# Moved attention and norm steps, split evacuations, and identity transposes placed in TensorE's waits

## The edit

A helper `keep_busy` transposes the identity into a PSUM bank that is free, a fixed number of times; nothing reads the result. Calls stand in the prologue of each layer (9, 20 and 9; ahead of them 40 more in layer 3 only), at the end of layer 3 (12, 28, 14), and in the three later stages (6 to 100 in a place). In turn 0 TensorE does the attention product, the transposes to tokens and those back after steps 1, 3 and 7, not 2, 6 and 9; the ScalarE gelus, the GpSimd power and the rounding of V move with them. In the last turn of a layer the second norm's transposes stand after steps 4 and 9, not 1 and 6. The evacuation of the first norm writes both rounded halves first, then both full values; the first product waits for the rounded ones alone (`xh_s`), and VectorE makes the low rest a chunk at a time.

```diff
--- before.py
+++ after.py
@@ -141,6 +141,12 @@
     return mm
+
+
+def keep_busy(pe, ps, bank, ident, count):
+
+    for _ in range(count):
+        pe.transpose(ps[:, bank, 0:P], ident[:], ident[:])
 
@@ -396,7 +402,7 @@
                   "xa_h_s xa_l_s k_mm v_mm q_mm neg_k neg_q pos_k elu_k elu_q q_read minus_s kk_s kv_done q_done tot_s warm_s "
-                  "den_s rec_s v_s v_h_s v_l_s wo_mm g1_s g2_s y1_s tr_a st_a ag_a var_a rs_a nm_a back_a evac_a x_l_s "
+                  "den_s rec_s v_s v_h_s v_l_s wo_mm g1_s g2_s y1_s tr_a st_a ag_a var_a rs_a nm_a back_a xh_s evac_a x_l_s "
                   "w1_mm h_s h_l_s w2_mm f2_s y2_s tr_b st_b ag_b var_b rs_b nm_b back_b evac_b")
@@ -450,7 +456,7 @@
                 return None
-            return {4: (s["evac_a"], g_of(L, 0)), 0: (s["h_s"], FC * g_of(L, 0)), 2: (s["f2_s"], g_of(L, 0)), 6: (s["evac_b"], g_of(L, 0))}[bank]
+            return {4: (s["evac_a"], KC * g_of(L, 0)), 0: (s["h_s"], FC * g_of(L, 0)), 2: (s["f2_s"], g_of(L, 0)), 6: (s["evac_b"], g_of(L, 0))}[bank]
 
@@ -491,12 +497,16 @@
 
-            return {0: (2, 6, 9), 1: (2, 5, 7)}.get(j, (0, 4, 6))
+            return {0: (1, 3, 7), 1: (2, 5, 7)}.get(j, (0, 4, 6))
+
+        def last_norm_steps(j):
+
+            return (4, 9, 5) if j == END else (1, 6, 2)
 
...
             n = len(tiles(L))
-            steps = {0: [(2, 0, 4)], 1: [(2, 1, 1), (3, 0, 5), (3, 1, 7)]}.get(j, [(j + 2, 0, 3), (j + 2, 1, 7)])
+            steps = {0: [(2, 0, 3)], 1: [(2, 1, 1), (3, 0, 5), (3, 1, 7)]}.get(j, [(j + 2, 0, 3), (j + 2, 1, 7)])
             return [x for x in steps if x[0] < n]
@@ -572,17 +582,15 @@
                 for n in range(FC):
-                    if n == 2 and norm is not None:
+                    if n == last_norm_steps(j)[2] and norm is not None:
                         norm_b(L, norm)
-                    if n == (5 if j == 1 else 4) and attn is not None and j > 0:
+                    if n == {0: 5, 1: 5}.get(j, 4) and attn is not None:
                         norm_a(L, attn)
...
                             v_low(L, t, c)
-                if j == 0:
-                    norm_a(L, attn)
                 if j == NL - 2 and L < LAYERS - 1:
@@ -694,9 +702,10 @@
                 for c in range(KC):
-                    act.activation(x_h[:, r, c, 0:w], ps[:, 4 + c, 0:w], ACT.Identity, bias=vec(L, "ln1_b", c), scale=vec(L, "ln1_s", c))
-                    e = act.activation(x1[:, r, c, 0:w], ps[:, 4 + c, 0:w], ACT.Identity, bias=vec(L, "ln1_b", c), scale=vec(L, "ln1_s", c))
-                e.then_inc(s["evac_a"], 1)
+                    e = act.activation(x_h[:, r, c, 0:w], ps[:, 4 + c, 0:w], ACT.Identity, bias=vec(L, "ln1_b", c), scale=vec(L, "ln1_s", c))
+                e.then_inc(s["xh_s"], 1)
+                for c in range(KC):
+                    act.activation(x1[:, r, c, 0:w], ps[:, 4 + c, 0:w], ACT.Identity, bias=vec(L, "ln1_b", c), scale=vec(L, "ln1_s", c)).then_inc(s["evac_a"], 1)
 
@@ -740,7 +749,7 @@
                     hidden(n)
-                    if n == {0: 2, 1: 3}.get(j, 1) and attn is not None:
+                    if n == {0: 1, 1: 3}.get(j, 1) and attn is not None:
                         gelus_a(L, attn)
@@ -817,7 +826,7 @@
 
-                wait(pe, s["evac_a"], g)
+                wait(pe, s["evac_a"], KC * g)
                 for c in range(KC):
@@ -836,9 +845,17 @@
                 pe.wait_ge(s["tot_s"], L + 1)
+                if fill(L):
+                    pe.wait_ge(*read_of(L, "q", fill(L)[0]))
+                else:
+                    pe.wait_ge(s["evac_b"], g_of(L, 0))
+                    keep_busy(pe, ps, 6, ident, 40)
                 product_a(L, 0)
+                keep_busy(pe, ps, 6, ident, 9)
                 tokens_a(L, 0)
+                keep_busy(pe, ps, 6, ident, 20)
                 channels_a(L, 0)
+                keep_busy(pe, ps, 6, ident, 9)
 
@@ -847,14 +864,14 @@
                     if n == 0:
-                        pe.wait_ge(s["evac_a"], g + 1)
+                        pe.wait_ge(s["xh_s"], g + 1)
                         if ffn == 0 and fill(L):
...
                     products(pe, ps[:, n % R_BANK, 0:w], [(*wpair(W_1, k, FF, n), x_h[:, r, k, 0:w], x_l[:, r, k, 0:w]) for k in range(KC)],
-                             between=(lambda: pe.wait_ge(s["x_l_s"], g + 1)) if n == 0 else None).then_inc(s["w1_mm"], 1)
+                             between=(lambda: pe.wait_ge(s["x_l_s"], KC * (g + 1))) if n == 0 else None).then_inc(s["w1_mm"], 1)
 
@@ -878,9 +895,9 @@
                         second_product(n - 2)
-                    if n == 1 and norm is not None:
+                    if n == last_norm_steps(j)[0] and norm is not None:
                         tokens_b(L, norm)
-                    if n == 6 and norm is not None:
+                    if n == last_norm_steps(j)[1] and norm is not None:
                         channels_b(L, norm)
@@ -896,8 +913,11 @@
                     turn(L, j)
+            keep_busy(pe, ps, 4, ident, 12)
             tokens_b(LAYERS - 1, len(WINDOW_TILES) - 1)
+            keep_busy(pe, ps, 4, ident, 28)
             channels_b(LAYERS - 1, len(WINDOW_TILES) - 1)
+            keep_busy(pe, ps, 4, ident, 14)
 
@@ -1021,8 +1041,9 @@
                 w, r = tiles(L)[t][1], t % 2
-                dve.wait_ge(s["evac_a"], g_of(L, t) + 1)
-                dve.tensor_tensor(x_l[:, r, :, 0:w], x1[:, r, :, 0:w], x_h[:, r, :, 0:w].bitcast(F32), ALU.subtract).then_inc(s["x_l_s"], 1)
+                for c in range(KC):
+                    dve.wait_ge(s["evac_a"], KC * g_of(L, t) + c + 1)
+                    dve.tensor_tensor(x_l[:, r, c, 0:w], x1[:, r, c, 0:w], x_h[:, r, c, 0:w].bitcast(F32), ALU.subtract).then_inc(s["x_l_s"], 1)
 
@@ -1465,7 +1486,9 @@
             tokens(A)
+            keep_busy(pe, ps, 0, ident, 22)
             channels(A)
+            keep_busy(pe, ps, 0, ident, 15)
             pe.wait_ge(s["wg_s"], 1)
@@ -1492,6 +1515,7 @@
                 second_product(q)
+            keep_busy(pe, ps, 7, ident, 16)
 
@@ -1764,8 +1788,10 @@
             to_tokens(pe, ps, 0, x, T, ident).then_inc(s["tr"], 1)
+            keep_busy(pe, ps, 6, ident, 30)
             pe.wait_ge(s["nm"], 1)
             to_channels(pe, ps, 2, yn, T, ident).then_inc(s["ch"], 1)
+            keep_busy(pe, ps, 6, ident, 22)
             pe.wait_ge(s["xs"], KC)
@@ -1776,6 +1802,7 @@
 
+            keep_busy(pe, ps, 2, ident, 100)
             pe.wait_ge(s["v_s"], 1)
@@ -1805,11 +1832,14 @@
             mm.then_inc(s["out_mm"], 1)
+            keep_busy(pe, ps, 6, ident, 24)
             pe.wait_ge(s["on_s"], 1)
...
 
+            keep_busy(pe, ps, 0, ident, 12)
             pe.wait_ge(s["oh_s"], KC)
             project(4, GLA_O, o_h, o_l, s["ol_s"]).then_inc(s["y_mm"], 1)
+            keep_busy(pe, ps, 0, ident, 12)
 
@@ -2005,8 +2035,10 @@
             to_tokens(pe, ps, 4, x, T, ident).then_inc(s["tr_a"], 1)
+            keep_busy(pe, ps, 0, ident, 30)
             pe.wait_ge(s["nm_a"], 1)
             to_channels(pe, ps, 4, tokens, T, ident).then_inc(s["back_a"], 1)
+            keep_busy(pe, ps, 0, ident, 14)
             pe.wait_ge(m.wr_in, 16)
@@ -2016,6 +2048,7 @@
             mm.then_inc(s["lt_mm"], 1)
+            keep_busy(pe, ps, 0, ident, 10)
             pe.wait_ge(s["oh_s"], 1)
@@ -2025,6 +2058,7 @@
             mm.then_inc(s["mask_mm"], 1)
+            keep_busy(pe, ps, 0, ident, 6)
             pe.wait_ge(s["b1_s"], 1)
```

## The program it belongs to

```
# layer 0 of the model, first part: four blocks of
q, k, v = x @ Wq + bq, x @ Wk + bk, x @ Wv + bv
Q, K = elu(q) + 1, elu(k) + 1
KV, Ksum = sum over all tokens of K * v, of K
V = Q * KV / (Q * Ksum + 1e-6)
x = ln(gelu(gelu(V @ Wo + bo)) + x)                   # "a": first norm
x = ln(gelu(gelu(x @ W1 + b1) @ W2 + b2) + x)          # "b": second norm
# then, each with a layer norm and a modulation ahead of it:
#   a top-2 mixture of 8 experts (256 -> 512 -> 256)
#   a gated linear attention scan (2 heads of 128) with an RMS norm
#   a top-1 mixture of 4 experts (256 -> 1024 -> 256) with a layer norm
```

## The kernel as it stood

| | |
|---|---|
| measured time, median of 3 (lowest, highest) | 1645.81 us (1634.81, 1665.74) |
| profiled execution's own time / span of the slowest core | 1626.36 us / 1624.8 us |
| spans of cores 0 to 7 | 1612.3, 1613.8, 1624.5, 1624.8, 1615.9, 1611.7, 1614.7, 1612.2 us |
| mean granted TensorE clock of cores 0 to 7 | 0.922, 0.912, 0.896, 0.894, 0.912, 0.923, 0.919, 0.910 |
| TensorE busy (matmul / weight loads) | 1384.3 us (85%) / 1139.8 us (70%) |
| VectorE, ScalarE, GpSimd busy | 950.2 us (58%), 910.2 us (56%), 698.3 us (43%) |
| matmuls on the core | 6702 |

### Profiler output for the unedited kernel

One profiled execution on the slowest core, in us unless ns is written; L12 is line 12 of the kernel. 1 busy time (PEld: TensorE's weight loads), 2 busy tenths in 40 slices (PEclk: granted clock), 3 DMA queues, 4 the chain that ended last, 5 costly groups with the idle time before them and its releaser, 6 DMA issues. The chain is left out here.

```text
span 1624.8 us, 22329 instructions; the slowest of 8 cores (1611.7 to 1624.8 us)
## 1 busy us (share of the span) xinstructions
PE 1384.3 (85%) x6702; PEld 1139.8 (70%) x6702; DVE 950.2 (58%) x1729; ACT 910.2 (56%) x1485; POOL 698.3 (43%) x527
## 2 busy tenths in 40 slices
PE   6996899998968999989968999989584999963496
PEld 6775777787857777778757777877473898853274
DVE  5466677753676777635666777536524564736301
ACT  2785565656875566567755656557444666532211
POOL 2443455545424555544434554455232754324011
PEclk8797999999988999999978999999786988876597
DMA  7120000000100000000200000000401433040000
GB/s 203 53 59 0 1 1 1 1 1 1 54 25 1 1 1 1 1 0 21 60 1 1 1 1 1 1 1 27 128 1 51 112 106 103 1 133 1 0 1 13
DMA packets 15804, 47.50 MB, mean 29 GB/s; under 512 B 1204, under 2 KB 6716, under 8 KB 12872
## 3 DMA queue, kind: packets, MB, share of 16 engines
q1 hardware_dynamic: 15688, 46.07, 9.7%
HBM read 45.52 MB, written 0.55 MB: 28 GB/s over the span
## 5 line engine op out<-in xcount | busy, mean ns | idle before, releaser
L580 POOL TENSOR_TENSOR h_l<-hf,h_h 128x512 fp32r<-128x512 f32 (+2 forms) x232 | 281.5, 1221 | 240.6 <-ACT h_h L737 240.6
L121 PE MATMUL ps<-x_h,whi 128*128 128x512 f32 (+2 forms) x824 | 320.2, 392 | 33.0 <-ACT x L698 23.2
L734 ACT ACTIVATE hf<-ps,prm 128x512 f32<-128x512 f32 (+2 forms) x232 | 149.0, 642 | 315.5 <-PE ps L126 241.1
L122 PE MATMUL ps<-x_h,wlo 128*128 128x512 f32 (+2 forms) x824 | 307.7, 377 | 0.0
L126 PE MATMUL ps<-x_l,whi 128*128 128x512 f32 (+2 forms) x824 | 245.4, 380 | 12.0 <-POOL x_l L548 5.7
L121 PEld LDWEIGHTS ps<-x_h,whi 128*128 128x128 f32 x824 | 163.0, 198 | 71.0 <-issue 44.8
L126 PEld LDWEIGHTS ps<-x_l,whi 128*128 128x128 f32 x824 | 152.6, 197 | 49.5 <-issue 23.5
L122 PEld LDWEIGHTS ps<-x_h,wlo 128*128 128x128 f32 x824 | 163.8, 199 | 23.5
L868 PE MATMUL ps<-h_h,whi 128*128 128x512 f32 (+2 forms) x464 | 170.6, 372 | 0.0
L869 PE MATMUL ps<-h_h,wlo 128*128 128x512 f32 (+2 forms) x464 | 169.9, 371 | 0.0
L1000 DVE RECIPROCAL V<-V 128x512 f32<-128x512 f32 (+2 forms) x50 | 146.1, 2921 | 5.2
(11 more groups left out here) (324 smaller groups left out, 2908.5 us busy)
## 6 DMA issues: line engine op xcount, KB each, us to landing
xcur<-in_wmoe SPq DMA_DIRECT2D x9, 1024.0 KB, 5.1
stage_b<-in_wl SPq DMA_DIRECT2D x16, 320.0 KB, 3.0
wide<-in_wmoe SPq DMA_DIRECT2D x5, 1024.0 KB, 5.0
xt<-in_x SPq DMA_DIRECT2D x8, 512.0 KB, 6.7
stage_b<-in_wl SPq DMA_DIRECT2D x16, 256.0 KB, 2.6
xcur<-in_wf SPq DMA_DIRECT2D x4, 1024.0 KB, 9.0
wide<-in_wmod SPq DMA_DIRECT2D x2, 1536.0 KB, 13.8
stage_a<-in_wl SPq DMA_DIRECT2D x4, 768.0 KB, 5.6
```

The source lines that it names most:

```text
L121: pe.matmul(out, wh, mh, start=start and i == 0, stop=False)
L122: pe.matmul(out, wl, mh, start=False, stop=False)
L580: pool.tensor_tensor(h_l[:, n % R_HH, 0:w], hf[:, n % R_HF, 0:w], h_h[:, n % R_HH, 0:w].bitcast(F32), ALU.subtract).then_inc(s["h_l_s"], 1)
L734: act.activation(hf[:, n % R_HF, 0:w], ps[:, n % R_BANK, 0:w], ACT.Gelu_apprx_tanh, bias=vec(L, "b1", n))
```

## Measured

The kernel now needs 3.3% less time.

Beside the kernel before on the same chip, the change took 1586.76 us (median of 4 runs, 1585.19 to 1587.28), and the ratio of its time to that of before was 0.9672, with a 95% interval of 0.9615 to 0.9729: faster by 3.3%. The kernel before was at 1634.81 and 1645.81 us there. Executions with one die at a lower clock, or over 1.5% above the fastest of their kernel, are left out of all ratios but not out of the medians; of the kernel before these were 1665.74 and 1706.08 us there. So about 30 us of the difference is there in both comparisons. The rest is time that the kernel before lost in the first one; its profile there has two cores held at a clock of 0.81 in the stage of the 8 experts, which accounts for 9 us of it.

A forecast was written before the change was run, and what follows sets the result against it. TensorE was taken to set the pace in the four layers, running at its lower level after stops. 36 us from the layers and 12 from the tail made 48 less, 1598 us, range 1572 to 1632.

The forecast's parts named there:

- The layers: Four layers: 11 us in each and 5 more in the three with such a last turn, 59 us, taken as 36.
- The stops of turn 0: Turn 0 of each layer: of stops of 2.7 and 3.1 us, moved steps and rounded halves take back 3 us.
- The fills in the prologues: Layer prologue and turn 0: about 12 and 8 us of low-clock work at full clock, worth 5 + 3 us.
- The last turn: Last turn of three layers: the 5.2 us stop goes, with 2 us of low clock; 5 stay after side effects.
- The split evacuation: Start of turn 0: first products wait for the rounded halves only; part of the 3 us taken back there.
- The stages behind the layers: Tail from 1425 to 1550 us: transposes and product stretches at full clock save 15 us at best, 12 taken.
- The other side, a hold at 0.81 spread by added activity: One 280 us layer, slowest core: hold costs 65 us, about 1663 us in all; slower by over 2%: 0.04.

The follow-up runs named there:

- both comparisons: The whole change against the kernel before, timed twice: 1586.76 us, ratio 0.9672; then again 1587.93 against 1617.34 us, ratio 0.9857.

## Afterwards

### Why the prediction was right about the time and wrong about where it comes from

The forecast was 1598 us, 48 less than 1646, from the fills in TensorE's waits above all; 1586.76 us was measured. The time lay in its range and on its side, but the sum got there by terms of the wrong sizes. That the 48 us look about right is partly luck: against the kernel before at 1617 us the change gains 29.4 us, and the larger distance in the first comparison (59 us from 1646) was in part a disturbance of that kernel. The layers were to give 59 us by their parts, cut to 36; from layer 0's sum to layer 3's last gelu the change took 22 us less (medians over the eight cores, 1104.4 to 1082.6).

**The main cause.** The attention steps of turn 0, moved from after steps 2, 6 and 9 to after 1, 3 and 7, make the kernel faster by 18 us (1599.34 against 1617.34 us when nothing else is changed), of the 29.4 us by which the whole change led in the same comparison. Turn 0 is bound by the chain of the attention part and its norm, not by TensorE's work: before, the sum was ready and VectorE waited 3.64 us for transposes that stood behind later products in TensorE's program; with the steps moved it waited 1.32 us, and the normalisation came 4.0 us sooner after the layer's sum. In medians over the eight cores that gives 11.5 us in layers 0 to 2 (1025.6 to 1014.1 from the first layer's sum to the last's) and 7 us in layer 3 (78.8 to 72.0). It is not the clock: identity transposes alone raised it there without such a gain, and with the steps moved turn 1 began 4.1 us sooner in layer 1 while the whole layer got only 3.6 us shorter, although turn 1 now started at full clock.

**The stops of turn 0 were sized at 3 us a layer, 12 in all.** This was the right place and too small a term: the waits were counted (2.7 and 3.1 us), but not that the chain which made them was itself held up by the order of the program. Measured: 18 us.

**The fills in the prologues were priced as low-clock work turned into full-clock work, 8 us a layer.** This step failed. With all fills and no moves the kernel took 1606.45 us, with only those behind layer 3 it took 1606.95; the ratios to the kernel before put the difference at 2 us, most of it in layer 3. In layer 1 the clock of the prologue and turn 0 rose from 0.78 to 0.93, and turn 1 began 0.5 us sooner. TensorE's products there feed a chain of ScalarE, VectorE and GpSimd; faster products only wait longer: in turn 0 of layer 1 the stop for the low rest grew from 1.2 to 2.2 us. The Trainium skill (TensorE: Matmul & The Clock Gate, Terms) puts the penalty of a throttled stretch at its length times the share of the clock that is missing. As a saving no run here agrees with that: by mean clocks and spans of core 1 the fills behind layer 3 took 38 us off that penalty (142 us before, 104 with them), and the kernel became 11 us faster; from the sum of layer 0 to that of layer 3 the fills of the prologues gave 0.7 us (1025.6 and 1024.9, medians over the cores) although they raised the clock.

**The last turn was to give 5 us a layer.** It gave next to nothing, as far as the runs show; none moved its steps alone. The wait of 5.2 us for the sum is gone, but its products then waited for each other's hidden layer (2.4 and up to 2.0 us). From layer 0's sum to layer 3's, all moves together take 1013.9 us and the steps of turn 0 alone 1014.1 (medians over the cores), so the last turn and the split evacuation together are worth 0.2 us in three layers. The 3 us by which all moves gain more than the steps alone (21 against 18) are for the most part in layer 3 (70.0 against 72.0), whose last turn was not changed.

**The split evacuation** was counted among the 3 us of turn 0. Alone it took 1615.58 against 1617.34 us, ratio 0.9992 (0.9971 to 1.0013). In layer 1 the first products waited 2.2 us less for the evacuation, but the low rest then stopped the first product of turn 0 for 3.3 us (1.2 before), and the layer became 0.4 us shorter (344.7 against 345.1). Only beside the moved steps may it pay: the 2 us in layer 3 named above have no other source among the moves, but no run shows this by itself.

**The stages behind the layers were priced at 12 us.** This step held: the fills there alone save 11 us (1606.95 against 1617.98), 9 of them behind the 8 experts, where the forecast had put them, and 2 ahead of their end (medians over the cores: 184.6 to 175.6 and 203.1 to 201.2 us). The transposes and router products of the chains run in about half the time (3.75 to 1.95 us). There TensorE's own transposes and products lie on the chain.

**The other side, a hold at 0.81 spread by added activity,** did not come about in the profiles: all 8 cores of both profiles of the change show only the levels 1.2 and 2.4 GHz. One of the change's eight timed executions took 1611.29 us, with mean clocks down to 0.928. The forecast priced such a hold over a layer of 280 us; a layer took 334 to 346 us from sum to sum, so the price would have been about 80 us (an estimate) and not 65. Nor do the fills prevent a low clock: with those behind layer 3 alone, two of five executions took 1650.09 and 1688.04 us, with mean clocks of 0.83 to 0.90 on one die and about 0.94 on the other. That the kernel before took 1635 to 1646 us in one comparison and 1617 in the others goes with two of its cores at 0.81 from 1300 to 1425 us (212.4 us against 203.1 for the norms and the experts); this is 9 us, just what its profiled execution (1626.36 us) took above 1617. Whether its timed runs, 17 to 28 us above 1617, had longer stretches of that kind was not seen and stays open.

### What to carry to other kernels

Price a fill by what waits for the product, not by the clock: identity transposes in TensorE's waits paid where TensorE's own work was on the chain (11 us in the chains of the last stages), and brought 0.5 to 2 us in four layers where another engine's chain set the pace, although the clock rose from 0.78 to 0.93. Before filling a wait, look at whether the chain behind it is held up by the order of TensorE's own program: moving the chain's transposes ahead of later products gave 18 us. And when the parts of a change are added up, measure the whole change again beside them: its lead was 3.3% in one comparison and 29 us, 1.8%, between the medians of the other, where the kernel before had lost less time of its own.

### What the runs showed of the hardware

TensorE had three clock levels, not two. Besides 1.2 and 2.4 GHz, two cores of the kernel before were at 0.81 of full speed throughout 1300 to 1425 us, in the stage of the experts, while cores 0 and 1 of the same die were at 1.00. So a clock between the two levels is not always a mean over both. Busy time by stretch, core 1, then core 2:

```profile
1300.00:1425.00 125.00, 119.62 (x585) 98.94 (x584) 81.06 (x120) 78.09 (x123) 53.34 (x32) 1.00 0.23 68
...
1300.00:1425.00 125.00, 124.82 (x553) 107.35 (x551) 77.02 (x115) 77.38 (x122) 53.70 (x33) 0.81 0.24 68
```

The Trainium skill (TensorE: Matmul & The Clock Gate, Seeing it yourself) describes a limiter that takes a whole die to 13/16 of the clock, 81.2%. The level agrees with the 0.81 here; that it takes the whole die does not, as cores 0 and 1 of that die were at 1.00.

An identity transpose costs 0.12 us of TensorE at full clock: 28 of them took 3.22 us at the end of layer 3 in the kernel with fills behind layer 3 alone (timeline, core 5):

```profile
1228.42 3.22 PE L149 MATMUL ps<-ident 128*128 128x128 f32 x28
1234.18 1.07 PE L142 MATMUL ps<-ident,f 128*128 128x128 f32 x8 [2.54 <-DVE f L220]
```

The 2.54 us left of the wait did not bring the low level back: the eight transposes behind it took 1.07 us, where they took 1.94 behind a wait of 5.6 us in the kernel before (core 1):

```profile
1233.00 1.94 PE L142 MATMUL ps<-ident,f 128*128 128x128 f32 x8 [5.59 <-DVE f L214]
```
